# A recommendation tower with its opening reordered and a chunk's loads split over two DMA queues

### Which function is being tuned?

```python
# e: [1024, 39, 16], one row of each of 39 embedding tables (1000 to 125000 rows) for every item
e = jnp.stack([tbl_0[ids[:, 0]], ..., tbl_38[ids[:, 38]]], axis=1)
x, outs = e, []
for W in (W0, W1):                      # W0: [128, 39*39], W1: [128, 128*39]
    inter = (x[:, :, None, :] * e[:, None, :, :]).reshape(B, x.shape[1] * 39, 16)
    x = jnp.einsum('bid,hi->bhd', inter, W)
    outs.append(x.sum(axis=-1))
h = jnp.concatenate([outs[0], outs[1], dense_ctx], axis=1)   # [1024, 272]
h = jnp.maximum(h @ W_top1 + b_top1, 0.0)                    # 512
h = jnp.maximum(h @ W_top2 + b_top2, 0.0)                    # 256
y = h @ W_top3
```

### What was edited?

- The eleven loads of a chunk are split: eight (`FRONT`) are issued by SyncE, three (`BACK`) by ScalarE, behind its copy of x1 of the chunk two before; for chunk 0 ScalarE issues four of the front ones too. VectorE's first group of products waits for the front loads, the others also for the back ones.
- Chunk 0 is stored in two steps: the first six gathers with the repeated rows, then the last four gathers.
- `STORES_AHEAD` begins at 1: the store of chunk 2 is issued ahead of the loads of chunk 1.
- W1 comes in eight pieces on ScalarE's queue during chunks 0 to 3, the MLP weights on the same queue after x1 of chunk 4 is copied, and the looked-up rows are stored by ScalarE.
- In the opening the id broadcasts use six PSUM banks instead of two, six one-hot buffers stand instead of four, and the order of the small parts on each engine is another.

```diff
 ...
+FIRST_PART = 1 + AGAIN
 ...
+SHARED = 4
 REPEATED = (CIRCLE, CIRCLE, 0, 1, 0, 0)
-LOADS = (
+FRONT = (
     (0, CIRCLE, 0, 2, CIRCLE_AT + A[0], A[1] - A[0]),
-    (0, CIRCLE, 2, 2, CIRCLE_AT + A[2], A[3] - A[2]),
     REPEATED,
     (CIRCLE, CIRCLE, 1, 2, CIRCLE_AT + C[0], C[1] - C[0]),
-    (CIRCLE, CIRCLE, 3, 1, CIRCLE_AT + C[2], 0),
     (2 * CIRCLE, CIRCLE, 0, 2, CIRCLE_AT + B[0], B[1] - B[0]),
-    (2 * CIRCLE, CIRCLE, 2, 2, CIRCLE_AT + B[2], B[3] - B[2]),
     (TAIL, SIXTH, 0, 4, CIRCLE_AT, SIXTH),
     (TAIL + SIXTH, SIXTH, 0, 4, CIRCLE_AT + 2 * SIXTH, SIXTH),
     (TAIL + 2 * SIXTH, SIXTH, 0, 4, CIRCLE_AT + 4 * SIXTH, SIXTH),
     (TAIL + 3 * SIXTH, 2, 0, 4, 0, 1),
 )
-SHARED_LOADS = 6
 ...
-HOTS = 4
-
-
-STORES_AHEAD = range(2, 24)
-W1_PIECES = 2
+HOTS = 6
+
+
+STORES_AHEAD = range(1, 24)
+W1_PIECES = 8
 ...
-        ids_ps = [x1_ps[:, 0:512], x1_ps[:, 512:1024]]
+        early_ps = [x1_ps[:, 0:512], x1_ps[:, 512:1024]] + [gram_ps[r][:] for r in range(BANKS)]
+        ids_ps = [early_ps[n if n < len(early_ps) else n % 2] for n in range(ALL_GROUPS)]
 ...
+        front_before = {c: (front_loaded[c % SLOTS], 16 * len(FRONT) * (c // SLOTS + 1)) for c in range(ALL)}
+        back_before = {c: (back_loaded[c % SLOTS], 16 * len(BACK) * (c // SLOTS + 1)) for c in range(ALL)}
+
 
 
         gathers = {c: GATHERS if span_of(c) is None else GATHERS - LOOKED_UP[span_of(c)] // PACK for c in range(ALL)}
-        gathers_before = {c: (gathered[c % EMB_SLOTS], 16 * sum(gathers[x] for x in range(c % EMB_SLOTS, c + 1, EMB_SLOTS)))
+        counted = {c: gathers[c] - (FIRST_PART if c == 0 else 0) for c in range(ALL)}
+        gathers_before = {c: (gathered[c % EMB_SLOTS], 16 * sum(counted[x] for x in range(c % EMB_SLOTS, c + 1, EMB_SLOTS)))
                           for c in range(ALL)}
-
-        stored_before = [(stored[c % 2], 16 * STORES * (c // 2 + 1)) for c in range(ALL)]
+        stored_before = [(stored[c % 2], 16 * (STORES * (c // 2 + 1) + (c % 2 == 0))) for c in range(ALL)]
 ...
+        def wait_for_rows(eng, c):
+            h = span_of(c)
+            eng.wait_ge(*stored_before[c])
+            if h is not None:
+                eng.wait_ge(small_stored, 16 * CHUNKS * (h + 1))
+            if c >= SLOTS:
+                eng.wait_ge(pairs_done, 3 * (c - SLOTS + 1))
+                eng.wait_ge(spread_done, c - SLOTS + 1)
 
         @block.sync
         def _(sp):
+            def store_part(c, lo, hi, row):
+                at, count = row * COLS, (hi - lo) * PACK * COLS
+                sp.dma_start(scratch[c, at:at + count].rearrange("(g p d) -> p g d", p=P, d=WIDTH),
+                             emb[:, c % EMB_SLOTS, lo:hi, :]).then_inc(stored[c % 2], 16)
+
             def store(c):
-                e = c % EMB_SLOTS
-                sp.wait_ge(*gathers_before[c])
-                for lo, hi, row in ((0, gathers[c], 0), (1, 1 + AGAIN, AGAIN_AT)):
-                    at, count = row * COLS, (hi - lo) * PACK * COLS
-                    sp.dma_start(scratch[c, at:at + count].rearrange("(g p d) -> p g d", p=P, d=WIDTH),
-                                 emb[:, e, lo:hi, :]).then_inc(stored[c % 2], 16)
-
-            def store_small(h):
-                sp.wait_ge(small_ready, groups_up_to(h))
-                skipped = SMALL - LOOKED_UP[h]
-                at, count = (CIRCLE_AT + CIRCLE - LOOKED_UP[h]) * COLS, LOOKED_UP[h] * COLS
-                for x in range(CHUNKS):
-                    c = FIRST_HOT + h * CHUNKS + x
-                    sp.dma_start(scratch[c, at:at + count].rearrange("(f b d) -> b f d", b=CB, d=WIDTH),
-                                 small_emb[x * CB:(x + 1) * CB, h, skipped:SMALL, :]).then_inc(small_stored, 16)
-
-            def load(c, parts):
-                h = span_of(c)
-                sp.wait_ge(*stored_before[c])
-                if h is not None:
-                    sp.wait_ge(small_stored, 16 * CHUNKS * (h + 1))
-                if c >= SLOTS:
-                    sp.wait_ge(pairs_done, 3 * (c - SLOTS + 1))
-                    sp.wait_ge(spread_done, c - SLOTS + 1)
-                load_parts(sp, c, parts)
-
-            def load_w1(n):
-                part = slice(n * FIELDS // W1_PIECES, (n + 1) * FIELDS // W1_PIECES)
-                sp.dma_start(w1_sb[:, part, :], w1[:, part, :]).then_inc(w1_loaded, 16)
+                if c == 0:
+                    sp.wait_ge(first_gathered, 16 * FIRST_PART)
+                    store_part(c, 0, FIRST_PART, 0)
+                    store_part(c, 1, 1 + AGAIN, AGAIN_AT)
+                    sp.wait_ge(*gathers_before[c])
+                    store_part(c, FIRST_PART, gathers[c], FIRST_PART * PACK)
+                else:
+                    sp.wait_ge(*gathers_before[c])
+                    store_part(c, 0, gathers[c], 0)
+                    store_part(c, 1, 1 + AGAIN, AGAIN_AT)
+
+            def load_front(c):
+                wait_for_rows(sp, c)
+                load_parts(sp, c, FRONT[0:SHARED] if c == 0 else FRONT, front_loaded)
 ...
-            for n in range(W1_PIECES):
-                load_w1(n)
             for c in range(ALL):
                 if c <= STORES_AHEAD.start or c > STORES_AHEAD.stop:
                     store(c)
                 if c in STORES_AHEAD:
                     store(c + 1)
-                h = span_of(c)
-                if h is not None and c == FIRST_HOT + h * CHUNKS:
-                    store_small(h)
-                load(c, LOADS[0:SHARED_LOADS] if c == 0 else LOADS)
-                if c == CHUNKS:
-                    for dst, src in ((wt1_sb[:], wt1), (wt2_sb[:], wt2), (b2_sb[:], b2), (wt3_sb[:], wt3)):
-                        sp.dma_start(dst, src).then_inc(mlp_loaded, 16)
+                load_front(c)
 ...
+            def load_back(c):
+                wait_for_rows(act, c)
+                if c == 0:
+                    load_parts(act, c, FRONT[SHARED:], front_loaded)
+                load_parts(act, c, BACK, back_loaded)
+
+            def store_small(h):
+                act.wait_ge(small_ready, groups_up_to(h))
+                skipped = SMALL - LOOKED_UP[h]
+                at, count = (CIRCLE_AT + CIRCLE - LOOKED_UP[h]) * COLS, LOOKED_UP[h] * COLS
+                for x in range(CHUNKS):
+                    c = FIRST_HOT + h * CHUNKS + x
+                    act.dma_start(scratch[c, at:at + count].rearrange("(f b d) -> b f d", b=CB, d=WIDTH),
+                                  small_emb[x * CB:(x + 1) * CB, h, skipped:SMALL, :]).then_inc(small_stored, 16)
+
+            def load_w1(n):
+                part = slice(n * FIELDS // W1_PIECES, (n + 1) * FIELDS // W1_PIECES)
+                act.dma_start(w1_sb[:, part, :], w1[:, part, :]).then_inc(w1_loaded, 16)
+
+            def load_mlp():
+                for dst, src in ((wt1_sb[:], wt1), (wt2_sb[:], wt2), (b2_sb[:], b2), (wt3_sb[:], wt3)):
+                    act.dma_start(dst, src).then_inc(mlp_loaded, 16)
 ...
             copy_ids(0)
             small_part(0, 0)
             copy_ids(1)
+            small_part(1, 0)
             small_part(0, 1)
-            small_part(1, 0)
             copy_ids(2)
             small_part(1, 1)
+            copy_ids(3)
             small_part(2, 0)
-            copy_ids(3)
+            for n in range(4, 8):
+                copy_ids(n)
             small_part(2, 1)
             small_part(3, 0)
+            copy_ids(8)
+            copy_ids(9)
             act.wait_ge(dense_loaded, 16 * 7)
             copy_dense(0)
             small_part(3, 1)
-            copy_ids(4)
-            copy_ids(5)
+            copy_ids(10)
+            copy_ids(11)
             copy_dense(1)
-            act.wait_ge(*stored_before[0])
-            load_parts(act, 0, LOADS[SHARED_LOADS:])
-            for n in range(6, ALL_GROUPS):
-                copy_ids(n)
+            load_back(0)
+            store_small(0)
+            load_back(1)
             for c in range(ALL):
                 k, s = divmod(c, CHUNKS)
+                if c == 3:
+                    store_small(1)
+                if c == 7:
+                    store_small(2)
                 if c >= 2:
                     for r in range(BANKS):
                         copy_gram(c - 2, r)
@@ -455,6 +484,13 @@
                 if k >= 1 and s == 3:
                     relu_hid2(k - 1)
                 copy_x1(c)
+                if c + 2 < ALL:
+                    load_back(c + 2)
+                if c < W1_PIECES // 2:
+                    load_w1(2 * c)
+                    load_w1(2 * c + 1)
+                if c == W1_PIECES // 2:
+                    load_mlp()
 ...
-                    dve.wait_ge(*loads_before[c])
+                    dve.wait_ge(*front_before[c])
+                    if c == 1:
+                        dve.wait_ge(w0_ready, 1)
                     if c >= 2:
                         dve.wait_ge(x1_done, c - 1)
+                if n == 1:
+                    dve.wait_ge(*back_before[c])
 ...
```

(108 more changed lines are left out.)

### Where does the old version spend its time?

The page is one execution under the profiler, slowest core; times in us unless marked ns, Lnnn a source line. Parts: engine busy times, 40 slices in busy tenths (PEclk is TensorE's granted clock), DMA queues, the critical chain, the costliest instruction groups (busy, mean ns, idle before and its releaser), DMA issues.

```text
span 422.7 us, 10635 instructions
## 1 busy us (share of the span) xinstructions
PE 391.5 (93%) x4494; PEld 372.1 (88%) x4494; DVE 204.9 (48%) x367; ACT 95.6 (23%) x232; POOL 269.2 (64%) x278
## 2 busy tenths in 40 slices
PE   2596869969999999999999999999999999999987
PEld 1366869969999999999999999999999999999886
DVE  2687769947273715461455345543644265505000
ACT  5460002301022201330232113110421032102302
POOL 5777777777777777777777777777777774000000
PEclk9999969979999999999999999999999999999989
DMA  7956566677216776776454455554545444300000
GB/s 253 303 114 120 122 132 146 130 178 193 52 13 131 186 146 126 152 163 129 103 104 91 86 114 120 105 129 112 112 88 113 89 94 112 104 2 2 2 2 0
DMA packets 92847, 47.26 MB, mean 112 GB/s; under 512 B 71520, under 2 KB 76272, under 8 KB 92480
## 3 DMA queue, kind: packets, MB, share of 16 engines
q1 hardware_dynamic: 83918, 44.03, 43.2%
q0 software_dynamic: 8704, 2.25, 6.2%
q10 hardware_dynamic: 178, 0.31, 0.3%
HBM read 42.61 MB, written 3.94 MB: 110 GB/s over the span
## 4 chain that ended last, share of the span: by engine, by line
PE 77%; POOL 10%; SPq 5%; issue 3%; DMA 3%; ACT 0%; DVE 0%; DVEq 0%
PE x_ps L635 38%; PE misc_ps L670 17%; POOL emb L338 10%; PE gram_ps L655 7%; PE x_ps L644 4%; PE misc_ps L686 3%; PE gram_ps L622 3%; SPq L254 3%; PE misc_ps L678 1%; PE misc_ps L679 1%; DMA emb<-table_dram,rows_sb 1%; SPq L272 1%; DMA items<-scratch 1%; PE hot_bank L608 1%; PE misc_ps L693 1%
## 5 line engine op out<-in xcount | busy, mean ns | idle before, releaser
L338 POOL DMA_INDIRECT emb<-table_dram,rows_sb x272 | 268.0, 985 | 82.8 <-issue 81.9
L635 PE MATMUL x_ps<-w,pairs 128*128 128x128 f32 x1536 | 200.3, 286 | 2.4 <-DVE pairs L476 1.9
L635 PEld LDWEIGHTS x_ps<-w,pairs 128*128 128x128 f32 x1536 | 184.5, 197 | 6.7 <-issue 2.7
L476 DVE TENSOR_TENSOR pairs<-items 128x512 f32<-128x512 f32 x224 | 140.3, 695 | 49.2 <-PE x_ps L635 27.2
L670 PE MATMUL misc_ps<-gram,w_sb 128*128 128x128 f32 x624 | 72.7, 279 | 1.1 <-DVE gram L534 1.1
L486 DVE TENSOR_TENSOR spread_e<-gram_ps,consts_sb 128x156 f32<-128x156 f32 x64 | 17.4, 313 | 115.8 <-PE gram_ps L622 112.6
L670 PEld LDWEIGHTS misc_ps<-gram,w_sb 128*128 128x128 f32 x624 | 71.9, 196 | 1.2 <-issue 1.2
L380 ACT COPY gram<-gram_ps 128x320 f32<-128x320 f32 x126 | 45.9, 459 | 39.4 <-PE misc_ps L679 24.0
L370 ACT COPY x_sb<-x_ps 128x512 f32<-128x512 f32 x32 | 18.7, 585 | 148.3 <-PE x_ps L635 142.8
L655 PE MATMUL gram_ps<-spread_e,x_sb 32*128 32x80 f32 x1024 | 36.3, 278 | 1.1 <-ACT x_sb L370 0.7
L655 PEld LDWEIGHTS gram_ps<-spread_e,x_sb 32*128 32x128 f32 x1024 | 31.5, 186 | 5.1 <-ACT x_sb L370 0.9
(11 more groups left out here) (43 smaller groups left out, 123.2 us busy)
## 6 DMA issues: line engine op xcount, KB each, us to landing
items<-scratch SPq DMA_DIRECT2D x159, 144.0 KB
items<-scratch SPq DMA_DIRECT2D x64, 72.0 KB
items<-scratch SPq DMA_DIRECT2D x93, 48.0 KB
emb<-table_dram,rows_sb POOLq DMA_INDIRECT x272
scratch<-emb SPq DMA_DIRECT2D x20, 80.0 KB
w_sb<-w_dram SPq DMA_DIRECT2D x1, 1280.0 KB
scratch<-emb SPq DMA_DIRECT2D x32, 40.0 KB
w_sb<-w_dram SPq DMA_DIRECT2D x1, 1216.0 KB
```

Source lines behind the costliest of these rows:

```text
L338: pool.indirect_dma_start(out=emb[:, e, g, :], out_offset=None, in_=table, in_offset=bass.IndirectOffsetOnAxis(ap=rows_sb[:, c, g:g + 1], ...
L476: last = nc.vector.tensor_tensor(pairs[:, buf, at + x, :], items[:, slot, FACTOR[n], :], items[:, slot, x, :], ALU.mult)
L635: mm = nc.tensor.matmul(x1_block(q), pairs[:, c % 2, 1 + g, q * P:(q + 1) * P], w0[:, g, :], start=(g == 0 and q % 2 == 0), stop=(g == GRO ...
```

### How fast was the old version?

| | |
|---|---|
| time, median of 3 runs | 421.72 us (418.21 to 422.73) |
| profiled execution, its own time | 424.49 us, span 422.7 us |
| granted TensorE clock, mean | 0.98 |
| TensorE matmuls busy | 391.5 us (93%) |
| VectorE busy | 204.9 us (48%) |
| ScalarE busy | 95.6 us (23%) |
| GpSimd busy | 269.2 us (64%) |
| DMA moved | 47.26 MB, mean 112 GB/s |

### What was predicted before the run?

TensorE's multiplies were taken to bound the kernel, so only the opening counts: -1.5 (chunk 2) - 6.1 (chunk 5) + 6.6 (second layer's wait) = -1, no change, 420.7 us, range 413 to 427.

### Did it help?

The kernel now needs 8.9% more time.

The changed kernel takes 463.73 us (median of 10 runs, 454.5 to 475.02) against 421.63 us before (10 runs, 418.21 to 424.9). The ratio is 1.0885, 95% interval 1.0811 to 1.0959: 9% slower. The ratio is taken from the four of the ten runs that lie within 1.5% of the fastest (median 458.9 us), so the loss is 37 us by these and 42 us by all ten, and the profiled execution (466.1 us) is one of the longer ones. The profiled execution has a span of 464.3 us against 422.7, 41.6 us more.

A forecast was written before the change was run, and what follows sets the result against it.

The forecast's parts named there:

- some 4 us of slack per chunk: Later in the kernel, after the opening: the three late loads have this slack and should cost nothing.
- The wait of the second layer for the MLP weights: First second layer, after chunk 4's copy: a new wait of about 4 us, with 2.6 us of clock behind it.
- The wait before chunk 5: Opening, 3.56 us before: 3.5 us gained by moving stores to ScalarE, and 2.6 more if the clock is left alone.
- The forecast's two figures: Before chunk 5: 3.5 us gained, and a remaining gap of about 2 us.
- The wait before chunk 2: Opening, 4.89 us before: hardly pays; VectorE begins chunk 2's products 1 to 2 us earlier than 56.59.
- a remaining gap of 2 us: Before chunk 5: if this gap leaves the clock alone, 2.6 us more are gained.

### Why was the prediction wrong?

The prediction said 420.7 us, no change, in a range of 413 to 427; the kernel takes 463.7 us.

**The main cause: ScalarE issues three of a chunk's loads too late, and this stood in the prediction as costing nothing.** It said that later in the kernel these loads have some 4 us of slack per chunk, and that only the opening counts, since TensorE is practically never idle from about 100 us on; so it was before (240.60 of 240.64 us busy from chunk 9 to chunk 31), and the late loads ended it. ScalarE issues them only when x1 of the chunk two before has been copied, which is the very moment at which VectorE becomes free to form the products of that chunk. In the period looked at in the trace (from the copy of x1 of chunk 11 on) the rows were there 6.4 us after the start of that copy, and VectorE ended the products and the diagonal 10.0 us after it; before the change it ended the products 4.5 us and the diagonal 6.4 us after it. A slack of about 4 us is there only against the products' own reader, the matmuls of the same chunk (before, the products ended at 184.37 and these matmuls began at 188.69). That leaves out that the Gram matmuls of the chunk two before wait for the diagonal of this one, and VectorE forms the diagonal behind all seven products. TensorE needs these Gram matmuls some 7.7 us after that copy (187.63 against 179.91 before), and the diagonal came 2.3 us too late.

From chunk 9 to chunk 31 the change cost 25.1 of the 41.6 us by which the profiled execution is longer: 14.6 us in which TensorE was idle, and 10.5 us because the same 2742 matmuls ran at a mean granted clock of 0.96 instead of 1.00. With nothing changed but these loads issued one chunk earlier from chunk 11 on, the stretch took 240.64 us again, as before the change, and the whole kernel 436.4 instead of 463.7 us. So the two queues in themselves cost nothing there. Another 3.3 us, between chunks 8 and 9, have the same cause by the trace: the late loads of chunk 9 made TensorE wait 1.94 instead of 0.23 us, and 64 matmuls behind it took 6.6 instead of 5.0 us. That the time of issue is the cause is shown by the run; that the diagonal is the link is read off the code and the trace. Forming the diagonal ahead of the last five products did not help (463.8 us).

The Trainium skill says on its page "DMA: Bandwidth & Descriptors", section "Issuing engines are not separate DMA queues", that starting DMAs from several engines only saves the sequencer time of issuing them, as they end up on the same 16 engines. The traces agree: with the split made alone in the kernel before chunk 5's copy of x1 came 4 us sooner, which the issue time that SyncE saved can explain (chunk 5's loads kept it for 3.49 instead of 5.76 us, other chunks' likewise), and with the loads early enough two queues gave the same 240.64 us as one. Its page "PSUM — Partial Sum Buffer", section "Engine vs sequencer instructions", calls ScalarE's and VectorE's queues strict FIFO; the run with the diagonal formed ahead of the last five products shows what that means here, since the 10.1 us of waits for the diagonal turned into 12.5 us of waits for what then stood behind it.

**The wait of the second layer for the MLP weights: the mechanism was right, the size too small.** The prediction had about 4 us of wait and 2.6 us of clock, 6.6 in all, with the weights landing 6 to 7 us after their issue. The first of them was issued at 100.44 us and the second layer began at 112.13, 11.7 us later; the wait was 8.40 us and the layer took 11.76 instead of 8.87 us. Together 11.4 us between chunks 4 and 5. The term that was too small is the landing, and not that of the large loads: the two of 512 KB landed 6.9 and 7.4 us after their issue, much as forecast. But the second layer waits for all four loads of these weights, and the last, of 1 KB, was issued at 101.83 and took 10.2 us, to about 112.0. The DMA engines were busy 93% of the time from 100.4 to 112.1; that this made it slow is likely, and was not tried. With the weights alone put back on SyncE's queue the 11.4 us went, but the opening ahead of them was 3.6 us longer in that execution, and the kernel took 458.5 instead of 463.7 us (ranges 452 to 463 and 454 to 475).

**The wait before chunk 5: forecast to shrink by 3.5 us and give back 2.6 us of clock; it grew.** TensorE waited 4.27 instead of 3.56 us, and until 93.73 instead of 90.77 us. The stores of the looked-up rows were issued at 75.7 us, near the forecast 74, but behind two pieces of W1 on the same queue, and SyncE could begin chunk 5's loads only at 82.4 us, later than before (81.2). That step took the order of the issues into account and not how full the queues are: these loads then landed 6.6 us after the last issue. With the back loads earlier and the weights back on SyncE's queue the wait was 4.89 us, and with the stores of looked-up rows back there too 5.16 us, so the stores' place was not what made it; W1 moving at the same time is a suspect that was not tried alone. In the execution with the back loads alone earlier, whose program is the same up to here, chunk 5 was not waited for at all: TensorE was late itself and came to it at 93.58. The forecast's two figures did not go together either: 3.5 us less of a wait of 3.56 us leaves no gap of 2 us, and with such a gap left TensorE would have won 1.5 us from coming earlier and 1.6 us here, 3.1 and not the 5.0 us that were counted, which makes the sum 422.6 instead of 420.7 us, no change either.

**The wait before chunk 2: forecast 1 to 2 us earlier; it was 0.9 us later.** VectorE began these products at 57.48 instead of 56.59 us. The prediction had seen that chunk 1's loads now stand behind the store of chunk 2, but not what it did: TensorE waited 5.17 us for chunk 1, where before it had not waited, and ran chunk 1 at the lower clock (32 matmuls in 6.47 instead of 3.81 us). So the opening's own gain was lost: ScalarE's copy of x1 of chunk 0 came at 41.13 instead of 46.53 us, that of chunk 1 at 63.85 instead of 63.01.

**What was right.** The second layer did get a wait for the MLP weights with a lower clock behind it, and chunk 1's loads did come to stand behind the store of chunk 2. Fewer loads on SyncE's queue did help in the opening: the split alone, in the kernel before, brought chunk 5's copy of x1 from 114.65 to 110.60 us. The same run took 15 us more in all (439.5 us), since from chunk 8 on the late loads cost it time too. Its loss from chunk 9 on is 15.3 us, that of the whole change 25.1 us, and this difference stays open.

### What carries over to other kernels?

Before a load is moved to another engine's queue, look where that engine stands in its program when the load must go out: a load behind the event that frees its reader is late by its whole issue and landing time, in each round, and no idle share of that engine (ScalarE was busy 23%) says so. Slack is to be counted to every wait that sits behind the reader in its engine's order, the waits for later chunks' results too, and not only to the reader's own output. Count every load that a wait stands for, the small last one too: 1 KB landed 10.2 us after its issue here, behind 1 MB that had landed after 6.9 and 7.4. On a TensorE that had not been idle for 240 us, fifteen gaps of at most 2.3 us cost 10.5 us in clock on top of 14.6 us of idle time.

### What did the runs show of the hardware?

Some short gaps were followed by a lower clock. In the changed kernel the granted clock was 1.00 from 205 to 210 us; after a gap of 2.32 us before 210.15 it was 0.50 from 211 to 212 (the level of 1.2 GHz) and 0.59 in the mean from 212.09 to 218.10. After a gap of 2.22 us before 357.12 it was 0.50 too (358 to 362 us), while after one of 1.66 us before 252.50 it stayed 1.00 (252 to 260 us). In the 22 chunks from 9 to 31 the lower clock made 10.5 us beside 14.6 us of idle time. I had counted on a remaining gap of 2 us to leave the clock alone.

What it costs to issue a store varies. Four stores of 32 KB took SyncE 2.18 us at 31.85 us before the change and 5.44 us at 73.82, just behind the MLP weights; ScalarE 2.90 us in the changed kernel, behind two pieces of W1; and SyncE 6.98 us where the weights stood ahead on its queue and W1 moved as well. The DMA engines were busy 85%, 90%, 107% and 97% of these stretches by the profile, so their load alone does not tell which will be slow.
